# Gated delta network with experts: the channel halves of eight of sixteen heads exchanged, four array tiles used, one PSUM region per kind of product

### What does this kernel compute?

```python
q = silu(conv(xn @ WqT))                  # k and v alike; conv: 4 taps along the tokens, per channel
k = k / max(norm(k), 1e-12)
alpha, beta = sigmoid(xn @ WaT + ba), sigmoid(xn @ WbT + bb)      # one of each per head
def step(S, xs):                          # S: 64 x 64 for each sequence and head
    kt, vt, qt, at, bt = xs
    v_old = einsum('bhij,bhj->bhi', S, kt)
    upd = vt - at[..., None] * v_old
    dS = upd[..., :, None] * kt[..., None, :]
    S = clip(at[..., None, None] * S + bt[..., None, None] * dS, -5.0, 5.0)
    return S, einsum('bhij,bhj->bhi', S, qt)
y = scan(step, zeros, (k, v, q, alpha, beta))
out = (y * silu(xn @ WgT + bg)) @ WoT
```

### What was edited?

The weights, taps and biases of q, k and v, and the decays that multiply keys and queries, are kept so that the second four pairs (hp 4 to 7) have their two heads in the opposite halves of the partitions. Six kinds of product (z0, key-query, both transposes, the state update and the state half of y) then write the other half for these pairs, and their sixteen products are issued in the order 0, 4, 1, 5, 2, 6, 3, 7. Each kind lies in half of two neighbouring banks, the first four pairs in the one and the others in the other. The key transpose moves into the next turn, y is split into a state half and a new half, and the gate products move to the key-query banks. The decays are computed by three activations in place of one. Initial loads of weights, taps and biases, and the stores of the gate logits, are split. The same splits occur in the third stage. Cut to its core:

```diff
             for a, name in enumerate("qkv"):
-                sp.dma_start(big["w_qkv"][:, a, :], dram["W%sT" % name]).then_inc(sems["w_in"][a], 16)
+                w_to, w_from = [ap.rearrange("p (h g c) -> p h g c", g=2, c=CK) for ap in (big["w_qkv"][:, a, :], dram["W%sT" % name])]
+                sp.dma_start(w_to[:, 0:HP // 2, :, :], w_from[:, 0:HP // 2, :, :]).then_inc(sems["w_in"][a], 16)
+                for g in range(2):
+                    sp.dma_start(w_to[:, HP // 2:HP, g, :], w_from[:, HP // 2:HP, 1 - g, :]).then_inc(sems["w_in"][a], 16)
...
-        kt_copied = sem("kt_copied")
+        kt_copied, ys_ps = sem("kt_copied"), sem("ys_ps")
...
-        E_BANK, C_BANK, Z_BANK, S_BANK, Y_BANK, D_BANK = 0, 1, 2, 3, 4, 5
+        E_BANK, D_BANK = 0, 5
+        C_AT, Y_AT, Z_AT, S_AT = (1, 0), (1, 256), (3, 0), (3, 256)
+        region = lambda at: PS[:, at[0]:at[0] + 2, at[1]:at[1] + 256]
+        flat2 = lambda ap: ap.rearrange("p (a h) t -> p a (h t)", a=2)
+        cell = lambda at, half, hp: ps[at[0] + hp // 4][head[half], at[1] + hp % 4 * CK:at[1] + hp % 4 * CK + CK]
+        crossed = lambda hp, h: 1 - h if hp >= HP // 2 else h
+        FOURS = [hp for m in range(HP // 2) for hp in (m, m + HP // 2)]
...
-                for hp in range(HP):
+                if f - LATE >= 1:
+                    pe.wait_ge(gate_ready, 4 * ((f - LATE - 2) // B + 1))
+                for hp in FOURS:
                     for h in range(2):
-                        last = mm(ps[6 + hp // 4][head[h], hp % 4 * P:(hp % 4 + 1) * P], kq[head[h], f % 2, hp, 0, :],
+                        last = mm(ps[6 + hp // 4][head[crossed(hp, h)], hp % 4 * P:(hp % 4 + 1) * P], kq[head[h], f % 2, hp, 0, :],
                                   kq[head[h], f % 2, hp, :, :].rearrange("p i t -> p (i t)"), start=True, stop=True)
                 last.then_inc(kq_ps, 1)
...
-            def turn_keys(f, z):
-                if ok(z + 1):
-                    pe.wait_ge(nvc_ready, z + 2)
+            def turn_keys(f, c):
+                if ok(c):
+                    pe.wait_ge(yc_ready, c + 1)
+                if f - LAG + 1 >= 0:
+                    pe.wait_ge(nvc_ready, f - LAG + 2)
                 elif f >= 1:
                     pe.wait_ge(kt_copied, f)
                     pe.wait_ge(km_ready, f)
-                for hp in range(HP):
+                for hp in FOURS:
                     for h in range(2):
-                        last = mm(ps[C_BANK][head[h], hp * CK:(hp + 1) * CK], kq[head[h], f % 2, hp, 0, :], ident[head[h], head[h]],
-                                  start=True, stop=True)
+                        last = mm(cell(C_AT, crossed(hp, h), hp), kq[head[h], f % 2, hp, 0, :], ident[head[h], head[h]], start=True, stop=True)
                 last.then_inc(kt_ps, 1)
...
-                for hp in range(HP):
+                if z >= 3:
+                    pe.wait_ge(yc_ready, z - 2)
+                for hp in FOURS:
                     for h in range(2):
-                        last = mm(ps[C_BANK][head[h], hp * CK:(hp + 1) * CK], v_in[head[h], z % 2, hp, :], ident[head[h], head[h]],
-                                  start=True, stop=True)
+                        last = mm(cell(C_AT, crossed(hp, h), hp), v_in[head[h], z % 2, hp, :], ident[head[h], head[h]], start=True, stop=True)
                 last.then_inc(vt_ps, 1)
...
-                for hp in range(HP):
+                    pe.wait_ge(s_ready, c - 1)
+                for hp in FOURS:
                     for h in range(2):
-                        last = mm(ps[Z_BANK][head[h], hp * CK:(hp + 1) * CK], kg[head[h], c % RING_KG, hp, :], st[head[h], bat(c), hp, :],
-                                  start=True, stop=True)
+                        last = mm(cell(Z_AT, crossed(hp, h), hp), kg[head[h], c % RING_KG, hp, :], st[head[h], bat(c), hp, :], start=True, stop=True)
                 last.then_inc(z0_ps, 1)
 
             def chain_w(c):
                 pe.wait_ge(r_ready, min(c + 2, NCH))
                 pe.wait_ge(x12_ready, c + 1)
                 pe.wait_ge(x11_ready, tau(c) + 1)
+                if c >= 1:
+                    pe.wait_ge(s_ready, c)
                 for hp in range(HP):
                     for h in range(2):
-                        last = mm(ps[Z_BANK][head[h], hp * CK:(hp + 1) * CK], xt[head[h], bat(c), hp, :], r[head[h], c % 2, hp, :],
-                                  start=True, stop=True)
+                        last = mm(cell(Z_AT, h, hp), xt[head[h], bat(c), hp, :], r[head[h], c % 2, hp, :], start=True, stop=True)
                 last.then_inc(w_ps, 1)
...
+
+            def chain_y_state(c):
+                pe.wait_ge(kgqg_ready, c + 1)
+                if c >= 1:
+                    pe.wait_ge(yc_ready, c)
+                pe.wait_ge(nvc_ready, min(c + 3, NCH))
+                for hp in FOURS:
+                    for h in range(2):
+                        last = mm(cell(Y_AT, crossed(hp, h), hp), st[head[h], bat(c), hp, :], qg[head[h], c % RING, hp, :],
+                                  start=(hp % 4 == 0), stop=False, skip_group_check=True)
+                last.then_inc(ys_ps, 1)
 
             def chain_s(c):
                 pe.wait_ge(w_ready, c + 1)
                 pe.wait_ge(kd_ready, c + 1)
-                if c >= 1:
-                    pe.wait_ge(s_ready, c)
-                if bat(c) == 1:
-                    pe.wait_ge(gate_ready, 4 * (tau(c) + 1))
+                for hp in FOURS:
+                    for h in range(2):
+                        last = mm(cell(S_AT, crossed(hp, h), hp), kd[head[h], c % RING_KD, hp, :], w[head[h], hp, :], start=True, stop=True)
+                last.then_inc(s_ps, 1)
+
+            def chain_y_new(c):
+                pe.wait_ge(p_ready, c + 1)
+                pe.wait_ge(ys_ps, c + 1)
                 for hp in range(HP):
                     for h in range(2):
-                        last = mm(ps[S_BANK][head[h], hp * CK:(hp + 1) * CK], kd[head[h], c % RING_KD, hp, :], w[head[h], hp, :],
-                                  start=True, stop=True)
-                last.then_inc(s_ps, 1)
-
-            def chain_y(c):
-                pe.wait_ge(p_ready, c + 1)
-                if c >= 1:
-                    pe.wait_ge(yc_ready, c)
-                for hp in range(HP):
-                    for h in range(2):
-                        o = ps[Y_BANK][head[h], hp * CK:(hp + 1) * CK]
-                        mm(o, st[head[h], bat(c), hp, :], qg[head[h], c % RING, hp, :], start=True, stop=False, skip_group_check=True)
-                    for h in range(2):
-                        o = ps[Y_BANK][head[h], hp * CK:(hp + 1) * CK]
-                        last = mm(o, w[head[h], hp, :], pT[head[h], c % RING, hp, :], start=False, stop=True, skip_group_check=True)
+                        last = mm(cell(Y_AT, h, hp), w[head[h], hp, :], pT[head[h], c % RING, hp, :],
+                                  start=False, stop=(hp % 4 == 3), skip_group_check=True)
                 last.then_inc(y_ps, 1)
...
-            def gates(c):
+            def gates(c, f):
                 t = tau(c)
-                if c >= 1:
-                    pe.wait_ge(yc_ready, c)
-                    pe.wait_ge(s_ready, c)
+                pe.wait_ge(p_ready, min(f + 1, NCH))
+                pe.wait_ge(m_ready, min(f + 1, NCH))
                 for j in range(4):
                     if j >= 2:
                         pe.wait_ge(gate_ready, 4 * t + j - 1)
                     for i in range(2):
                         hp = 2 * j + i
-                        last = mm(ps[(Y_BANK, S_BANK)[j % 2]][:, i * B * CK:(i + 1) * B * CK], wg[:, hp * P:(hp + 1) * P],
+                        last = mm(ps[6 + j % 2][:, i * B * CK:(i + 1) * B * CK], wg[:, hp * P:(hp + 1) * P],
                                   xT[:].rearrange("p (b t) -> p b t", b=B)[:, :, t * CK:(t + 1) * CK], start=True, stop=True)
                     last.then_inc(gate_ps, 1)
...
                     chain_z0(z)
                 if ok(f + 1):
                     cum(f + 1)
+                if ok(f - 1):
+                    turn_keys(f - 1, c - 1)
...
                 if ok(c):
+                    chain_y_state(c)
                     chain_s(c)
-                    chain_y(c)
-                if ok(f):
-                    turn_keys(f, z)
-
+                    chain_y_new(c)
...
-                fn(gb[:, f % 2, :, :], by_hp(E_BANK), ACT.Exp).then_inc(gb_ready, 1)
+                fn(gb[:, f % 2, 0:HP // 2, :], by_hp(E_BANK)[:, 0:HP // 2, :], ACT.Exp)
+                for h in range(2):
+                    last = fn(gb[head[h], f % 2, HP // 2:HP, :], by_hp(E_BANK)[head[1 - h], HP // 2:HP, :], ACT.Exp)
+                last.then_inc(gb_ready, 1)
...
-                fn(nv[:, c % 2, :, :], by_hp(C_BANK), ACT.Copy).then_inc(nvc_ready, 1)
+                fn(flat2(nv[:, c % 2, :, :]), region(C_AT), ACT.Copy).then_inc(nvc_ready, 1)
...
```

(64 more changed lines are left out.)

### Where does the old version spend its time?

The page is one execution under the profiler, slowest core; times in us unless marked ns, Lnnn a source line. Parts: engine busy times, 40 slices in busy tenths (PEclk is TensorE's granted clock), DMA queues, the critical chain, the costliest instruction groups (busy, mean ns, idle before and its releaser), DMA issues.

```text
span 1492.6 us, 58127 instructions
## 1 busy us (share of the span) xinstructions
PE 1227.9 (82%) x25554; PEld 1030.9 (69%) x25618; DVE 1189.4 (80%) x1829; ACT 866.4 (58%) x1751; POOL 630.3 (42%) x632
## 2 busy tenths in 40 slices
PE   5775999898855467999899999899899899898781
PEld 3332566565523457889889889889889889888771
DVE  5898989888999389778778778778778778778715
ACT  3465767686755445565565665665665665664430
POOL 3475000000375444545545545555455455554320
PEclk9698999999996678999999999999999999999985
DMA  9353333442568523223233233233233233231100
GB/s 296 72 199 127 144 130 138 148 152 108 186 164 156 123 61 64 64 58 72 56 66 73 51 71 72 50 72 73 49 72 70 53 63 66 64 63 40 29 8 4
DMA packets 250785, 135.39 MB, mean 91 GB/s; under 512 B 213875, under 2 KB 231546, under 8 KB 250496
## 3 DMA queue, kind: packets, MB, share of 16 engines
q1 hardware_dynamic: 244576, 119.65, 30.1%
q0 software_dynamic: 5952, 11.97, 4.3%
HBM read 68.78 MB, written 64.49 MB: 89 GB/s over the span
## 4 chain that ended last, share of the span: by engine, by line
PE 48%; ACT 9%; DVE 5%; issue 4%; another core or an unknown queue 0%; DMA 0%; POOL 0%; POOLq 0%; SPq 0%; ACTq 0%; DVEq 0%
PE PS L861 7%; PE PS L947 5%; PE PS L985 4%; PE PS L961 4%; PE PS L958 4%; PE PS L924 4%; PE PS L846 4%; PE PS L873 4%; ACT gam L1051 3%; PE PS L900 3%; PE PS L908 3%; PE PS L934 2%; PE PS L887 2%; PE PS L974 2%; ACT gate L1117 2%
## 5 line engine op out<-in xcount | busy, mean ns | idle before, releaser
L624 DVE SCALAR_TENSOR_TENSOR conv<-PS,taps,conv 128x1023 f32<-128x1023 f32 (+2 forms) x288 | 363.3, 1280 | 38.6 <-ACT conv L428 31.6
L377 PE MATMUL PS<-xT,w_qkv 128*128 128x512 f32 x384 | 207.2, 668 | 63.4 <-DVE conv L624 50.7
L377 PEld LDWEIGHTS PS<-xT,w_qkv 128*128 128x128 f32 x384 | 74.5, 210 | 151.9 <-DVE conv L624 75.6
L1176 POOL TENSOR_TENSOR nv<-nv,k_norm 128x512 f32<-128x512 f32 x64 | 66.8, 1044 | 231.8 <-ACT nv L1058 231.8
L428 ACT ACTIVATE conv<-PS,taps 128x1024 f32<-128x1024 f32 x96 | 106.5, 1109 | 76.4 <-PE PS L377 75.2
L1225 DVE TENSOR_REDUCE rows_x<-prod 128x2 f32<-128x2 f32 (+18 forms) x304 | 130.9, 430 | 10.4
L1165 POOL TENSOR_TENSOR kg<-kq,gb 128x512 f32<-128x512 f32 x64 | 83.0, 1296 | 131.1 <-PE PS L961 125.0
L1107 ACT ACTIVATE yc<-PS 128x512 f32<-128x512 f32 x64 | 38.2, 597 | 164.1 <-PE PS L961 164.1
L861 PE MATMUL PS<-kq 64*64 64x128 f32 x2048 | 130.8, 279 | 2.0 <-DVE pT L1283 1.9
L438 ACT ACTIVATE act_out<-conv,conv_bias 128x1024 f32<-128x1024 f32 x96 | 110.1, 1146 | 33.8 <-DVE conv L624 30.2
L958 PE MATMUL PS<-qg,st 64*64 64x64 f32 x2048 | 124.6, 220 | 0.0
(11 more groups left out here) (219 smaller groups left out, 3003.1 us busy)
## 6 DMA issues: line engine op xcount, KB each, us to landing
qkv_scratch<-act_out SPq DMA_DIRECT2D x96, 512.0 KB, 2.7
kq<-qkv_scratch SPq DMA_DIRECT2D x128, 256.0 KB, 4.0
v_in<-qkv_scratch SPq DMA_DIRECT2D x64, 256.0 KB, 5.3
moe_in<-zero SPq DMA_DIRECT2D x8, 320.0 KB, 6.3
rows_in<-moe_in POOLq DMA_DIRECT2D x8, 320.0 KB, 4.3
moe_out<-rows_out POOLq DMA_DIRECT2D x8, 320.0 KB, 3.1
res<-in_x SPq DMA_DIRECT2D x8, 256.0 KB, 5.8
w<-in_w SPq DMA_DIRECT2D x1, 2048.0 KB, 11.7
```

The costliest lines, as they stand in the source:

```text
L377: last = mm(ps[2 * (u % 3) + half][:], w[:, a, hp * P:(hp + 1) * P], xT[:, b * T + half * 512:b * T + (half + 1) * 512], start=True, stop= ...
L624: d.scalar_tensor_tensor(out=out, in0=pair_of(u)[:, 0:T - s], scalar=taps[:, hp, a, TAPS - 1 - s:TAPS - s], in1=out, op0=ALU.mult, op1=ALU ...
```

### What were the times without the change?

| what | value |
|---|---|
| time, median of 3 | 1501.01 us (1497.31 to 1501.59) |
| profiled execution: time, span | 1494.27 us, 1492.6 us |
| granted TensorE clock, mean of the span | 0.936 of full speed |
| busy share of TensorE, its weight loads, VectorE, ScalarE, GpSimd | 82%, 69%, 80%, 58%, 42% |

### What happened to the run time?

Slower: a run takes 8.9% more time than it did.

The changed kernel takes 1629.45 us (1624.75 to 1644.58, 4 runs) against 1499.16 us for the kernel before beside it: a ratio of 1.089 (95% interval 1.081 to 1.097). It is slower by 130 us.

What follows compares the result with a forecast made beforehand. TensorE's order was taken to set the pace of the second stage. From 1501 us, 98 us saved (1.6 us a chunk, about 61 of 64 chunks) and 3 us added for the first stage gave 1406 us, range 1350 to 1465.

Steps and rivals of the forecast that it cites:

- The tiles: TensorE, second stage: two diagonal 64x64 tiles work at once now; four, with crossing ones, should overlap.
- five groups of sixteen 64-column products: TensorE: z0, both transposes, state update and state half of y, each falling from about 0.93 to 0.62 us.
- Key-query: TensorE's key-query products, second stage: forecast to fall from 1.9 to 1.0 us a chunk.
- the time saved on TensorE arrives: Second stage: of 2.5 us a chunk saved on TensorE, 1.6 shortens the chunk, 14.0 to 12.4 us, about 61 chunks, 98 us.
- the 2.5 us a chunk: TensorE, second stage: saving of the five groups and key-query together, taking TensorE to about 10.3 us a chunk.
- the case in which the tiles don't overlap: Crossing tiles keep 29 ns a pass; longer ScalarE chain and new bank waits add 0.5 us a chunk: 1535 us; slower 0.09.
- VectorE's time: Second stage: VectorE's 11.2 us a chunk stay; its waits for y and the keys, 1.9 us a chunk, shrink.
- ScalarE: Second stage: two more activations, about 0.6 us a chunk; state half of y waits for its copies of w and next values.
- The first stage: Before about 620 us: it gains small loads, perhaps 3 us.
- the hoped-for 95 us: Whole kernel: 98 us saved in the second stage against 3 us added in the first, 1501 to 1406 us.

### Why was the prediction wrong?

It forecast 1406 us; the kernel took 1629 us, against 1499 us before.

**The tiles: right.** The forecast was that products on crossing tiles overlap with those on the diagonal ones, and that five groups of sixteen 64-column products fall from 0.93 us to 0.62 us each. In the trace of the changed kernel, at full clock, three groups follow each other on TensorE:

```profile
1003.05 0.69 PE L968 MATMUL PS<-qg,st 64*64 64x64 f32 x32
1003.57 0.65 PE L977 MATMUL PS<-w,kd 64*64 64x64 f32 x32
1004.03 1.10 PE L985 MATMUL PS<-pT,w 64*64 64x64 f32 x32
```

The first two use four tiles, and the next group begins 0.52 and 0.46 us after them; the 0.62 us, taken from the 32x32 products, was too cautious. The third uses the two diagonal tiles alone and keeps their 29 ns a record, or 0.93 us, as before. Key-query, forecast to fall from 1.9 to 1.0 us, takes 1.10 us at full clock where it took 1.97. TensorE's busy time fell from 12.8 to 11.5 us a chunk, at a granted clock of 0.89 where it had been 1.00.

**The failed step: that the time saved on TensorE arrives.** The prediction took 1.6 of the 2.5 us a chunk as saved, 12.4 us a chunk for 14.0, and left the new bank waits to the case in which the tiles don't overlap. The chunk took 16.3 us, though the tiles overlap. In the change z0 (the decayed keys times the state) and the state update lie in the two halves of the same two banks, and z0, the first product of a turn, waits until VectorE has read the state update of the turn before. The sum has no term for it. The wait is easily read as one turn too old: z0 is called for the next chunk, so the `c - 1` of its `pe.wait_ge(s_ready, c - 1)` asks for the update that VectorE does at the head of this very turn, behind all that it had left over from the last. Before, z0 needed only the update of the chunk four before its own, which VectorE does two turns earlier, and each engine could run ahead of the other through an uneven period.

**The main cause of the slowdown is this wait, with the loop that it closes.** In the change TensorE stands 3.0 us a chunk before z0. With z0 and the state update put in banks of their own, at the price of two tiles at work in place of four for both kinds, the kernel took 1480 us, 149 us less, and the wait was gone; that is 1.3% under the kernel before. The wait has a partner: added alone to the kernel before, it cost 46 us. The partner is the key transpose. The change moves it behind z0 to the head of the next turn, and VectorE takes the peak of the keys early in its order, so it stands 2.5 us a chunk for it (0.6 before) and is late with the next state update. With only that peak moved behind the first part of the inversion the kernel took 1535 us, 95 us less; with only the state update moved to the end of its own turn, it took 1549 us.

The wait stands for the shared banks, not for data. The Trainium skill's "PSUM — Partial Sum Buffer", section "PSUM bank collisions raise a hardware error", says that TensorE writing and VectorE reading one bank in the same group of 32 partitions at once is an error, disjoint columns included; no run here shows it, and a kernel with the bare wait removed was not tried.

**VectorE's time: too low, both parts.** The forecast was that its 11.2 us a chunk stay and its 1.9 us of waits shrink. It is busy 12.2 us, and its waits for y, the keys and z0 make 3.7 us ((8.0 + 105.8 + 47.3) / 43). The growth in busy time lies in its products over two SBUF operands, which the change does not touch: over the whole run they take 261.8 us where they took 212.5 us. This is not the main cause, since with the state update moved they took more, 284.7 us, and the kernel was 80 us faster than the change; how much of the 130 us it carries no run separates.

**The clock: not foreseen.** With TensorE idle in every turn its granted clock fell from 1.00 to 0.89 in 700-1400 us; in single turns it stood between 1.00 and 0.78. The products of z0 ran at the upper level (2.4 GHz) in 19 of 43 turns, in 0.69 us, and wholly at the lower (1.2 GHz) in 19, in 1.13 us; TensorE had stood 1.7 us before the former on average and 4.0 us before the latter. This lengthens the loop: VectorE's wait for z0 is 0.90 us in turns at full clock and 1.34 in slowed ones, that for the keys 2.03 and 2.80. Over 63 turns the means (3.55 us for both in 700-1300 us) stand 0.62 us above the full-clock values: an estimate of 39 us for the clock on this path, as a consequence of the wait. With the separate banks it was 0.97.

**ScalarE: small, as forecast. The first stage: more than forecast in part.** The three decay activations take 1.15 us (0.38 + 0.77) where one took 0.60 us. Before the state half of y TensorE waits for ScalarE's copy of the next values 17.0 us in 43 chunks. For the first stage the forecast was 3 us more. The first state update comes 10.8 us later in the profile of the changed kernel, with the clock of the first stage at 0.82 where it was 0.88; with the same first stage at 0.86 or 0.87, in three variants, it comes 1.3 to 7.5 us later. That ScalarE's additions would limit the stage once the banks are separated is plausible: there TensorE still waits 18.3, 16.8, 11.8 and 11.3 us in 600 us for four ScalarE results, 1.4 us a chunk. Of the hoped-for 95 us, that kernel shows 18. How much more could be had with all four kinds off shared banks stays open.

### What carries over to other kernels?

When two products come to share a PSUM bank and its accesses are kept apart by semaphores, as here, each consumer of the one becomes a gate for the other: write down, for every pair, which engine reads last and where that reader stands in its own program order, before counting the saving. Put into one bank what the same engine releases at nearly the same time, and not the first product of a turn with the last result of the previous one; this is advice drawn from the one pairing that was slow, and no run here tried another. Where engines have uneven turns, a wait for an update of the same turn in place of one two turns older takes away the slack that evened them out; read the iteration number in such a wait with the caller's argument, not the name.

### What did the runs show of the hardware?

Four 64x64 tiles do work at once in fp32, also with a tile of the same rows and one of the same columns: sixteen 64-column products, 32 records, take 0.46 us to the start of the next group, 14.4 ns a record, against 29 ns on the two diagonal tiles. The 32x32 products with half the columns take 0.62 us, 19.4 ns a record, by the same measure on their two tiles in the trace of the kernel before (16.2 ns from record to record within the group), so that figure was no general floor of issue.

VectorE's products over two SBUF operands can become longer when the order of the engines shifts; over all shapes they take 261.8 us where they took 212.5 us, though some shapes became shorter. These are two of the same shapes before (L1223) and after (L1250), 700-1400 us, records | busy us, mean ns:

```profile
L1223 DVE TENSOR_TENSOR prod<-x,half_way 128x768 f32<-128x768 f32 x12 | 11.4, 952 | 0.0
...
L1223 DVE TENSOR_TENSOR prod<-x,half_way 128x512 f32<-128x512 f32 x13 | 9.0, 692 | 0.4
```

```profile
L1250 DVE TENSOR_TENSOR prod<-x,half_way 128x768 f32<-128x768 f32 x10 | 13.1, 1308 | 0.0
...
L1250 DVE TENSOR_TENSOR prod<-x,half_way 128x512 f32<-128x512 f32 x10 | 11.7, 1174 | 0.3
```

In the changed kernel the 128x768 product starts at 1419.65 us and takes 1.31 us, between GpSimd's key product (1419.09 us, 1.06 us) and its gated output (1420.10 us, 1.99 us, where 1.26 us is its shortest). The Trainium skill's "SBUF — State Buffer", section "SBUF: two separate sides", says that VectorE with two SBUF inputs and GpSimd lock each other out of a shared port for a whole instruction. The trace agrees with it for GpSimd: the gated output takes 1.26 to 1.28 us in the 33 chunks in which it overlaps none of these products and 1.51 to 2.00 us in the 31 in which it does. VectorE's 128x512 products take 0.69 us on average where they overlap no GpSimd instruction (5) and 0.94 us where they do (27), but the 128x1024 ones take 1.22 us either way. No run here varied it alone.
